# Two graph attention layers on eight cores: weights in thirds, output in two parts, a last unit of its own

## The edit

Wq and Wk of layer 0 are loaded in six pieces of 128 columns, query and key in turn, into buffers of their own; they were two loads into the buffers of the negated scores and of the probabilities. The factor of each row (not zero, times the inverse of the sum) is one small operation on VectorE, and GpSimd only copies it 32 wide. The output projection's sum is issued as two groups of heads and then the third. Each engine's order is written out for the last unit: the copies of the transposed probabilities alternate between ScalarE and VectorE, and VectorE also makes the shares and the low parts of the heads, in two parts. The result is stored in halves.

```diff
@@ sync: loads and store
+            def load_third(_, n):
+                c, which = divmod(n, 2)
+                cols = slice(c * P, (c + 1) * P)
+                sync.dma_start(thirds[which][c].rearrange("p (c o) -> p c o", c=CH),
+                               weights[0, "qk"[which]].rearrange("(c p) o -> p c o", p=P)[:, :, cols]
+                               ).then_inc(thirds_loaded[which][c], 16)
...
-            load_rows(Unit(0, UNITS))
-            load_weights(0)
-            load_weights(1)
...
+                (load_rows, 0, 0), (load_third, 0, 0), (load_third, 0, 1), (load_third, 0, 2), (load_third, 0, 3),
+                (load_third, 0, 4), (load_third, 0, 5), (load_bias, 0, 0), (load_rows, 1, 0), (load_weights, 0, 2),
+                (load_bias_row, 0, 0), (load_bias, 1, 0), (load_weights, 0, 3), (load_bias_row, 0, 1),
...
+                sync.dma_start(out[u.t][i * P:(i + 1) * P, :], rows_of(u)[:, i, :]).then_inc(stored, 16)
@@ scalar: order of the start, and of the last unit
-            third_high(0, 0)
-            for i in range(TILES):
-                rows_high(Unit(0, UNITS), i)
...
+                (normalise, 0, 0), (normalise, 0, 1), (third_high, 0, 0), (third_high, 0, 1), (rows_high, 0, 0),
+                (rows_high, 0, 1), (third_high, 0, 2), (third_high, 0, 3), (third_high, 0, 4), (third_high, 0, 5),
...
+                (heads_high, 6, 0), (exps, 7, 9), (heads_high, 6, 1), (copy_last, 7, 4), (exps, 7, 10),
+                (exps, 7, 11), (copy_last, 7, 6), (copy_last, 7, 8), (copy_last, 7, 10), (copy_share, 7, 0),
+                (copy_share, 7, 1), (heads_high, 7, 0), (heads_high, 7, 1),
@@ gpsimd
-                nc.gpsimd.tensor_tensor(share[:, :, :], nonzero[:, :, None].to_broadcast(wide),
-                                        inverse[:, :, None].to_broadcast(wide), ALU.mult
-                                        ).then_inc(share_done, 1)
+                nc.gpsimd.tensor_copy(share[:, :, :], head_share[:, :, None].to_broadcast([P, HEADS * TILES, HEAD])
+                                      ).then_inc(share_done, 1)
@@ vector
+            def share_last(u, part):
...
+                dve.wait_ge(exp_done, u.count(2 * HEADS, 2 * GROUP * (2 + part)))
+                nc.vector.reciprocal(inverse[:, heads], sums[u.k % 2][:, groups, :, :].rearrange("p g q a -> p (g q a)")
+                                     ).then_inc(guard_done, 1)
...
+                nc.vector.tensor_copy(share[:, heads, :],
+                                      head_share[:, heads, None].to_broadcast([P, (2 - part) * GROUP * TILES, HEAD])
+                                      ).then_inc(share_done, 1)
...
+            def copy_last(u, step):
...
+                nc.vector.tensor_copy(probT_of(step), misc_bank[BANK_OF["last"][step % 2]][:, :]
+                                      ).then_inc(last_copied[1], 1)
...
+                (negate_scores, 7, 8), (copy_last, 7, 1), (negate_scores, 7, 9), (copy_last, 7, 3),
+                (scale_heads, 6, 0), (negate_scores, 7, 10), (negate_scores, 7, 11), (scale_heads, 6, 1),
+                (add_value_bias, 7, 1), (result, 6, 0), (result, 6, 1), (copy_last, 7, 5), (copy_last, 7, 7),
+                (copy_last, 7, 9), (copy_last, 7, 11), (share_last, 7, 0), (share_last, 7, 1), (scale_heads, 7, 0),
+                (heads_low, 7, 0), (scale_heads, 7, 1), (heads_low, 7, 1), (result, 7, 0), (result, 7, 1),
@@ tensor
+                for k in range(CH)[part_groups(part)]:
...
+                (turn_last, 7, 0), (turn_last, 7, 1), (spread_share, 6, 0), (scores, 7, 2), (turn_last, 7, 2),
+                (weigh_values, 6, 0), (spread_share, 6, 1), (turn_last, 7, 3), (turn_last, 7, 4),
+                (weigh_values, 6, 1), (project_v, 7, 1), (turn_last, 7, 5), (begin_out, 6, 0), (end_out, 6, 0),
+                (begin_out, 6, 1), (end_out, 6, 1), (turn_last, 7, 6), (turn_last, 7, 7), (turn_last, 7, 8),
+                (turn_last, 7, 9), (turn_last, 7, 10), (turn_last, 7, 11), (spread_share, 7, 0),
+                (weigh_values, 7, 0), (spread_share, 7, 1), (weigh_values, 7, 1), (begin_out, 7, 0),
+                (end_out, 7, 0), (begin_out, 7, 1), (end_out, 7, 1),
```

More of the change, by code:

```diff
@@ L149, in build @@
         misc_bank = [psum(f"misc_bank{i}") for i in range(3)]
[L152 to L155, removed]
         late_staging = sb("late_staging", [P, CH * H])
-        matrices = [(0, n) for n in "qkvo"]
-        w_loaded = [sem(f"w_loaded{i}") for i in range(4)]
+        staging = {"v": blocks[:, :, :].rearrange("p a b -> p (a b)")[:, 0:CH * H],
+                   "o": moved[:, :, :].rearrange("p a b -> p (a b)")[:, 0:CH * H]}
+        key_thirds = [probT[:, 0, :, :], probT[:, 1, :, :], values[1][:, :, :]]
+        thirds = [[late_staging[:, c * CH * P:(c + 1) * CH * P] for c in range(CH)],
+                  [t.rearrange("p a b -> p (a b)")[:, 0:CH * P] for t in key_thirds]]
+        thirds_loaded = [[sem(f"third_loaded_{n}{c}") for c in range(CH)] for n in "qk"]
+        w_loaded = {n: sem(f"w_loaded_{n}") for n in "vo"}
         late_loaded = sem("late_loaded")
@@ L178, in build @@
         probT_copied = sem("probT_copied")
-        last_copied = sem("last_copied")
+        last_copied = [sem(f"last_copied{i}") for i in range(2)]
         sharesT_copied = sem("sharesT_copied")
@@ L220, in build, with in_order, call @@
         residual_done = sem("residual_done")
[L222 to L228, removed]
+        def in_order(done):
+            def call(stage, k, i):
+                if 0 <= k < UNITS and (stage, k, i) not in done:
+                    done.add((stage, k, i))
+                    stage(Unit(k, UNITS), i)
+            return call
         def moved_heads(u):
@@ L335, in move_blocks @@
                                        ).then_inc(blocks_moved[u.k % 2], 16)
[L337 to L348, removed]
@@ L367, in _, with store, load_bias_row @@
[L367 to L371, removed]
+            def store(u, i):
+                if u.layer == 0:
+                    return
+                sync.wait_ge(result_done, u.count(TILES, i + 1))
+                sync.dma_start(out[u.t][i * P:(i + 1) * P, :], rows_of(u)[:, i, :]).then_inc(stored, 16)
+            def load_bias_row(u, which):
+                tile = (v_bias, o_bias)[which][u.layer]
+                sync.dma_start(tile[:, :], biases[u.layer, "vo"[which]].rearrange("(a c) -> a c", a=1).to_broadcast([P, H])
+                               ).then_inc(bias_rows_loaded[u.layer, "vo"[which]], 16)
@@ new lines, in load_second_bias_rows @@
+            def load_second_bias_rows(u, _):
+                if u.k == 1:
+                    for which in range(2):
+                        load_bias_row(Unit.of(1, 0, UNITS), which)
+            call = in_order(set())
+            for stage, k, i in (
+                (load_rows, 0, 0), (load_third, 0, 0), (load_third, 0, 1), (load_third, 0, 2), (load_third, 0, 3),
+                (load_third, 0, 4), (load_third, 0, 5), (load_bias, 0, 0), (load_rows, 1, 0), (load_weights, 0, 2),
+                (load_bias_row, 0, 0), (load_bias, 1, 0), (load_weights, 0, 3), (load_bias_row, 0, 1),
+                (load_rows, 2, 0), (load_bias, 2, 0), (load_rows, 3, 0), (load_bias, 3, 0),
+            ):
+                call(stage, k, i)
@@ L372, in slot @@
+            for k in range(-ahead, SLOTS):
                 for stage, role, i in (
-                    (move_blocks, project, 1), (store, late, 0), (stack_qk, ahead, 0),
-                    (load_late_weights, norm, 0), (load_second_layer_biases, norm, 0), (stack_qk, ahead, 1),
+                    (move_blocks, project, 1), (store, late, 0), (store, late, 1), (stack_qk, ahead, 0),
+                    (load_late_weights, norm, 0), (load_second_bias_rows, norm, 0), (stack_qk, ahead, 1),
                     (move_blocks, norm, 0),
@@ L376, in slot @@
                 ):
[L377 to L386, removed]
+                    call(stage, k + role, i)
+            sync.wait_ge(stored, 16 * B * TILES)
         @block.gpsimd
@@ L489, in weights_low @@
                     return
-                l, n = matrices[i]
+                n = "qkvo"[i]
                 pool.wait_ge(w_high_done, i - 1)
-                nc.gpsimd.tensor_tensor(w_low[l, n][:, :, :].rearrange("p c o -> p (c o)"), staging[i],
-                                        w_high[l, n][:, :, :].rearrange("p c o -> p (c o)").bitcast(F32), ALU.subtract
+                nc.gpsimd.tensor_tensor(w_low[0, n][:, :, :].rearrange("p c o -> p (c o)"), staging[n],
+                                        w_high[0, n][:, :, :].rearrange("p c o -> p (c o)").bitcast(F32), ALU.subtract
                                         ).then_inc(pool_low_done, 1)
-            invert_deviation(Unit(0, UNITS))
-            def slot(unit):
+            call = in_order(set())
+            for stage, k, i in (
+                (invert_deviation, 0, 0),
+            ):
```

(152 more changed lines are left out.)

110 lines of the change are left out of this document (69 added, 41 removed).

## The program it belongs to

```python
def attention(h, adj_terms, Wq, Wk, Wv, bv, Wo, bo):      # adj_terms = 2*adj in layer 0, adj in layer 1
    q, k = heads(h @ Wq.T), heads(h @ Wk.T)
    v = heads(h @ Wv.T + bv)
    scores = einsum('bqhd,bkhd->bhqk', q, k) * 384 ** -0.5 + adj_terms
    scores = where(any(scores != 0, -1), scores, -inf)
    out = einsum('bhqk,bkhd->bqhd', nan_to_num(softmax(scores)), v)
    return out.reshape(b, n, 384) @ Wo.T + bo

for layer in (0, 1):
    h = maximum(layernorm(x), 0)
    x = x + attention(h, ...)
```

## Baseline

| | before |
|---|---|
| time, median of 3 runs | 233.65 us (232.73 to 234.36) |
| the profiled execution's own time | 232.6 us |
| its span on the slowest core | 230.8 us |
| TensorE, matmuls, busy | 195.0 us (84%) |
| VectorE busy | 181.7 us (79%) |
| ScalarE busy | 175.6 us (76%) |
| GpSimd busy | 178.5 us (77%) |
| DMA, mean | 147 GB/s |
| GpSimd's share of the chain that ended last | 50% |

### Profiler output for the unedited kernel

One profiled execution on the slowest core, in us unless ns is written; L12 is line 12 of the kernel. 1 busy time (PEld: TensorE's weight loads), 2 busy tenths in 40 slices (PEclk: granted clock), 3 DMA queues, 4 the chain that ended last, 5 costly groups with the idle time before them and its releaser, 6 DMA issues.

```text
span 230.8 us, 5572 instructions; the slowest of 8 cores (227.2 to 230.8 us)
## 1 busy us (share of the span) xinstructions
PE 195.0 (84%) x1712; PEld 161.7 (70%) x1712; DVE 181.7 (79%) x570; ACT 175.6 (76%) x532; POOL 178.5 (77%) x180
## 2 busy tenths in 40 slices
PE   0494895998988999899989889899989996699863
PEld 0394894885786878687868669877977685359553
DVE  2457689999999899989998899989997996243211
ACT  2726979986989798979987896989698959646620
POOL 2117988889899999999999698889894989928230
PEclk9999998599999999999999999999999999569977
DMA  6997013896999547965479229931993089600101
GB/s 158 276 262 226 15 40 111 216 251 149 141 215 241 138 117 173 246 147 132 92 224 233 51 55 240 224 78 40 241 245 72 19 208 255 206 4 0 68 3 68
DMA packets 16926, 33.93 MB, mean 147 GB/s; under 512 B 3072, under 2 KB 11520, under 8 KB 16896
## 3 DMA queue, kind: packets, MB, share of 16 engines
q1 hardware_dynamic: 16896, 33.57, 57.3%
HBM read 8.13 MB, written 1.57 MB: 42 GB/s over the span
## 4 chain that ended last, share of the span: by engine, by line
POOL 50%; issue 23%; DVE 8%; PE 6%; DMA 6%; ACT 3%; SPq 3%; POOLq 1%; ACTq 0%; DVEq 0%
POOL half L425 19%; POOL half L434 10%; POOL headsT_low L460 7%; DMA moved<-w0o 6%; POOL guard L438 6%; POOL rows L473 4%; PE misc_bank L1077 4%; DVE neg L762 2%; DVE blocks L783 2%; PE misc_bank L1033 2%; ACT prob L582 2%; POOL inv_dev L406 2%; POOL shift L411 1%; DVE rowsT_low L718 1%; POOL share L449 1%
## 5 line engine op out<-in xcount | busy, mean ns | idle before, releaser
L582 ACT ACTIVATE prob<-neg,guard 128x256 f32<-128x256 f32 x192 | 95.0, 499 | 2.5 <-DVE blocks L783 2.5
L762 DVE CUSTOM_DVE_ANT_0 neg<-score_bank,bias 128x256 f32<-128x256 f32 x192 | 69.7, 415 | 3.3 <-PE score_bank L897 3.2
L425 POOL TENSOR_TENSOR half<-neg 128x512 f32<-128x512 f32 x48 | 61.4, 1287 | 13.0 <-DVE guard L762 12.0
L783 DVE STREAM_TRANSPOSE blocks<-prob 128x1024 f32<-128x1024 f32 x35 | 41.8, 1224 | 1.1 <-DMA moved<-blocks 1.1
L582 ACT ACTIVATION_READ_ACCUMULATOR prob<-neg,guard 128x1 f32 x192 | 36.8, 192 | 0.0
L434 POOL TENSOR_TENSOR half<-half 128x512 f32<-128x512 f32 x24 | 31.9, 1328 | 1.9
L897 PE MATMUL score_bank<-qk 32*128 32x256 f32 (+1 forms) x408 | 29.2, 324 | 2.8 <-DVE guard L762 2.8
L897 PEld LDWEIGHTS score_bank<-qk 32*128 32x128 f32 (+1 forms) x408 | 21.1, 194 | 10.6 <-issue 4.4
L640 ACT ACTIVATE qk<-misc_bank 128x512 fp32r<-128x512 f32 x24 | 14.2, 592 | 13.5 <-PE misc_bank L1033 13.1
L956 PE MATMUL values_bank<-moved,values 128*32 128x256 f32 x280 | 22.6, 411 | 1.4 <-DMA moved<-blocks 1.4
L730 DVE TENSOR_TENSOR qk<-misc_bank,qk 128x512 fp32r<-128x512 f32 x24 | 16.5, 687 | 8.8 <-ACT qk L640 8.8
(11 more groups left out here) (97 smaller groups left out, 558.9 us busy)
## 6 DMA issues: line engine op xcount, KB each, us to landing
moved<-blocks SPq DMA_DIRECT2D x112, 160.0 KB, 3.4
qk<-qk SPq DMA_DIRECT2D x28, 128.0 KB, 2.4
qk<-qk SPq DMA_DIRECT2D x28, 64.0 KB, 2.1
rows<-x SPq DMA_DIRECT2D x4, 384.0 KB, 11.7
out<-rows SPq DMA_DIRECT2D x4, 384.0 KB, 3.3
bias<-adj SPq DMA_DIRECT2D x4, 256.0 KB, 11.9
neg<-w0q SPq DMA_DIRECT2D x1, 576.0 KB, 6.6
prob<-w0k SPq DMA_DIRECT2D x1, 576.0 KB, 8.1
```

The costliest lines, as they stand in the source:

```text
L425: nc.gpsimd.tensor_tensor(half[:, step % GROUP:step % GROUP + PAIR, :, :], n[:, :, :, 0:N // 2], n[:, :, :, N // 2:N], ALU.add).then_inc(h ...
L582: nc.scalar.activation(prob[:, (u.k * HEADS + step) % PROB, q, :], neg[:, step % NEG, q, :], ACT.Exp, scale=-1.0, bias=guard[u.k % 2][:, g ...
L762: nc.vector.tensor_tensor_reduce(out=neg[:, step % NEG, q, :], in0=score_bank[step % GROUP][:, q * N:(q + 1) * N], in1=bias[u.t][:, q, :], ...
L783: nc.vector.transpose(blocks[:, :, pair * n:(pair + 1) * n].rearrange("p a (b i) -> p b a i", i=HEAD), prob[:, at:at + PAIR, :, :].rearran ...
```

## Measured

The kernel now needs 1.4% more time.

The changed kernel took 235.8 us against 232.73 us for the kernel before (medians of five runs each): a ratio of 1.0135, 95% interval 1.0079 to 1.0192. It is slower by about 3.1 us. One of its runs, 244.01 us with the cores of one die at a lower clock, is left out of the ratio as a slow one. Its profiled execution took 234.56 us with a span of 232.6 us.

The account below looks back on a forecast made before the run. Three stretches were taken to matter: the start, the middle with GpSimd nearly without gaps, and the last unit's almost serial stages. +1 - 2 + 1 = 0 us gave 233.5 us, range 230.3 to 236.6.

Parts of the forecast that it names:

- +1 us at the start: Start: thirds make ScalarE and VectorE treat two thirds ahead of the rows, some 0.5 us; Wo's load issues later; 1 us added.
- -2 us in the middle: Middle, GpSimd nearly without gaps: copying shares takes 0.9 us instead of 1.48; three to four of seven count, 2 us off.
- +1 us in the last unit: Last unit: shares made behind VectorE's last copy cost more than low parts, output and store give back; 1 us added.
- 1.6 us: Last unit: VectorE makes the shares behind the last copy, ahead of the weighing, where GpSimd's 1.48 us lay hidden; about 1.6 us.
- Copy 3 ahead of the scaling: Last unit, VectorE's order: copy 3 stands ahead of the scaling that now begins at 204.57 us; no time of its own.
- 0.6 for the low parts on VectorE: Last unit, first part: low parts cost 0.69 us on VectorE instead of about 1.25 on GpSimd, set against the shares.
- the output begun on two groups and the store in halves: Last unit: output begins on two groups and the final store is half as large; named as gains, without a time.
- The strongest other side: GpSimd's copy takes 0.6 us, seven shares give 0.9 each, last unit's engines overlap: about 228 us; faster by over 1%: 0.28.

## Review

### Why the prediction was wrong

The kernel became 1.35% slower (1.0079 to 1.0192) where no change was forecast. The forecast was a sum of three terms: +1 us at the start, -2 us in the middle, +1 us in the last unit. The runs put the first two near nothing and the third near +3 us.

**The last unit, the main cause.** The prediction saw the mechanism: VectorE would make the last unit's shares behind its last copy, ahead of the weighing, where GpSimd had made them beside the copies. It put 1.6 us on that and subtracted the gains of the new order, +1 us in sum. The term was mis-sized: with the last unit alone put back to the old engines and order, the kernel took 230.55 us, so the new last unit costs 5.6 us (1.0135 against 0.9893). The shares themselves took about what was put on them, 1.48 us (218.24 to 219.72 us). What the 1.6 us left out is what stands behind the shares. In the kernel before, the weighing of the first eight heads, 1.93 us, began ahead of the last copy (216.75 against 217.35 us), and the scaling began 0.81 us after the last copy ended. With the shares behind the copies, TensorE's list holds the shares' transposes ahead of the weighing, so both came after the copies, behind a wait of 2.18 us. On two of the eight cores the weighing still took 1.93 us, and from the last copy to the scaling it was 4.03 us, 3.2 us more than before. On the other six the granted clock fell from 1.00 to 0.50 (2.4 to 1.2 GHz) behind the wait, the same weighing took 2.97 to 3.58 us, and the stretch 5.05 to 5.69 us, so there the clock cost a further 1.0 to 1.7 us. Moving the first shares ahead of the copies in VectorE's list, and nothing else, took the kernel from 235.8 to 232.83 us, 3.1 us by the ratios (1.0003 against 1.0135), and the weighing to 1.93 us on every core. This is the larger part of the outcome, and by that run it is shown; how it divides between the order and the clock is read from one trace.

**Copy 3 ahead of the scaling.** On VectorE the last unit's copy 3 stands ahead of the scaling of the unit before. The prediction named this order but gave it no time of its own. Swapping the two alone gave 234.52 us, 1.7 us less by the ratios (1.0063 against 1.0135), with overlapping intervals; by the core medians the last copy came 0.8 us sooner. With the first shares moved as well the ratio was 0.9964 (0.9924 to 1.0005), which does not settle whether they add up. The rest of the 5.6 us, 0.7%, stays while the copies are split: VectorE's copies came every 1.50 us for two heads, where ScalarE alone needed 1.41 us, so the split freed an engine without shortening the chain.

**The gains set against it were real, and two of them had been put at nothing.** The prediction's 1.6 us less 0.6 for the low parts on VectorE (0.69 for 1.25 us) is already its +1; the output begun on two groups and the store in halves were named and given no time. By the medians of the eight cores' start times, the way from the scaling to the output projection went from 3.62 to 2.24 us in the changed kernel, and to 2.85 us with the output on two groups and the old last unit. From there to the last addition it was 3.57 instead of 4.71 us. In the kernel before, TensorE waited 1.79 us ahead of the output projection, and the clock fell to 0.50 in it on seven of eight cores; in the changed kernel that wait was about 0.4 us and the projection ran at 1.00. Behind the last addition 0.6 us went with the halved store (2.89 instead of 3.52).

**The middle.** The forecast was 2 us off, from seven shares of which three or four would count, and a copy of about 0.9 us. The copy took 0.82 us instead of 1.48, but with the copy alone the kernel took 233.01 us, a ratio of 1.0007 (0.9959 to 1.0056): no gain is seen, and 2 us lie outside that interval. The step that failed is that a GpSimd without gaps passes its savings on. GpSimd and VectorE were both nearly full, and GpSimd waited longer for VectorE's next negated scores (0.50 us, where it had waited 0.16). The shares of units 2 and 3 stood 23.94 us apart, as before (23.93). A gain of 2.5 us did come with the old last unit (0.9893), but not from the copy: with the output projection in two parts and the store in halves added to the copy, and weights loaded as before, the kernel took 230.97 us (0.987). Nor did it come in the middle: with the old last unit the last copy ended at 216.89 us against 216.44 before, and what is gained lies behind it, in the output projection and the store. The Trainium skill, "GPSIMD Engine Reference", section "Engine selection", puts two-input work on GpSimd at about twice VectorE's time and one-input work near line rate. The trace agrees on the first: the subtraction that makes the low parts, 128x512, took 1.29 us on GpSimd and 0.69 on VectorE; no run here tries the second, and the copy's 0.82 us against the product's 1.48 us is only in keeping with it. A cheaper operation need not be a faster kernel.

**The start.** One us was added because two thirds are treated ahead of the rows and Wo's load is issued later. No such cost was seen: with and without thirds the kernel took 230.55 and 230.97 us (0.9893 and 0.987), but the intervals, about 0.7% and 2% wide, are too wide to show 1 us. The core medians are closer: GpSimd made its first shares at 48.73 us with thirds and 48.79 without in these two runs, and at 48.64 us in the kernel before and 48.77 in the changed one.

The strongest other side that the prediction named was a faster kernel, near 228 us. The slower one lay within its range of times, but the case for it stood in the trace of the kernel before: the copies and the shares had been read as durations, and the weighing that ran beside the last copy had not been read at all.

### What to carry to other kernels

When a stage moves to another engine, ask what ran beside it and stands behind it now: a stage of 1.5 us cost 3.1 us here because the next one, 1.93 us long, had been running beside the last copy, and because the clock fell behind the wait on most cores. Put work whose inputs are ready into an engine's list ahead of the work that waits; moving one stage gave back 3.1 us, where the cheaper operation on GpSimd alone gave nothing that could be seen. And where two engines are both nearly full, try a saving on one of them alone before counting it.

### What the runs showed of the hardware

VectorE's small operations on the shares took longer while GpSimd was at work. In the run with the shares moved ahead, VectorE's timeline shows:

```profile
209.74 0.55 DVE L845 SCALAR_TENSOR_TENSOR head_share<-largest,inverse 128x16 f32<-128x16 f32 x1
210.32 1.47 DVE L852 COPY share<-head_share 128x512 f32<-128x512 f32 x1
```

and GpSimd's:

```profile
209.51 0.74 POOL L469 TENSOR_TENSOR headsT_low<-headsT,headsT_high 128x256 fp32r<-128x256 f32 x1 [0.21 <-ACT headsT_high L674]
210.21 1.29 POOL L432 TENSOR_TENSOR half<-neg 128x512 f32<-128x512 f32 x1
```

With GpSimd idle, at the end of the changed kernel, the same two operations took 0.17 and 0.43 us; here 0.55 and 1.47 (0.54 to 0.55 and 1.46 to 1.47 on the eight cores), and each ends within 0.3 us after GpSimd's operation (210.25 and 211.50), which had started first. The Trainium skill, "SBUF — State Buffer", section "Who interferes with whom", says that a VectorE instruction with two inputs in SBUF contends with a GpSimd instruction that reads SBUF, and that one in a two-port mode, which a copy can enter, contends with GpSimd as well, whichever issues first holding the shared ports for its whole instruction. These rows agree; that this copy was in such a mode is not shown apart. The 1.4 us held up no weighing, since the shares were not needed until 218.97 us.

The granted clock was the other surprise: in the last unit the stage that ran at 0.50 was the one behind TensorE's long wait, and not on every core. In the kernel before, behind a wait of 1.79 us, it was the output projection, on seven of eight cores (five of eight with the copy alone). In the changed kernel, behind a wait of 2.18 us, it was the weighing, on six of eight (four of eight with unit 6 scaled first, 2.17 us). In the four runs where these waits were gone or shorter (at most 1.03 us: both with the shares moved, both with the old last unit) neither stage ran below 1.00 on any of the 32 cores. On the slowest cores, in half-microsecond slices of the profile, the clock was still at 1.00 when TensorE started again and fell within the next microsecond: in the changed kernel TensorE started at 219.77 us, the clock was 1.00 until 220.0 us and 0.59 in the next slice, and in the kernel before it started at 222.37 us, with 1.00 until 222.5 us and 0.66 in the next.
